# Cross-attention with a quantized feed-forward: reordering the opening, and how keys and queries are spread over the partitions

**Profiler page.** How to read it: one execution, slowest core, us unless ns; L and a number is a source line. 1 busy time by engine, 2 the same in 40 slices (tenths; PEclk the granted TensorE clock), 3 DMA queues, 4 the chain that set the end, 5 groups by cost and what they waited for, 6 DMA issues and landing times.

```text
span 281.1 us, 5977 instructions
## 1 busy us (share of the span) xinstructions
PE 222.7 (79%) x1994; PEld 183.4 (65%) x1994; DVE 200.6 (71%) x568; ACT 170.9 (61%) x464; POOL 136.6 (49%) x139
## 2 busy tenths in 40 slices
PE   4998879699998996999999997888399991002992
PEld 2667667578777875778777875667299990002991
DVE  6354864687876892877896786774845799998933
ACT  1255876577886874596776885874534598493010
POOL 0165397568998975687977968904000000000000
PEclk9999999899999997999999999999779997555898
DMA  6474476876476756466866465000000000000003
GB/s 175 110 233 152 129 170 176 301 153 182 140 171 161 259 123 174 113 167 176 278 154 160 116 151 160 2 0 2 0 2 0 1 3 0 0 0 0 0 0 117
DMA packets 17049, 31.02 MB, mean 110 GB/s; under 512 B 2440, under 2 KB 12152, under 8 KB 17020
## 3 DMA queue, kind: packets, MB, share of 16 engines
q1 hardware_dynamic: 16526, 30.49, 39.9%
q10 hardware_dynamic: 494, 0.16, 0.2%
HBM read 23.17 MB, written 7.47 MB: 109 GB/s over the span
## 4 chain that ended last, share of the span: by engine, by line
PE 55%; DVE 15%; issue 11%; ACT 6%; DMA 6%; SPq 3%; POOL 1%; DVEq 0%; ACTq 0%; POOLq 0%
PE bank L508 12%; PE bank L468 6%; PE bank L489 6%; PE bank L475 6%; PE bank L697 5%; PE bank L690 5%; PE bank L526 4%; PE bank L545 3%; ACT region_z L773 2%; DMA k_rows<-region_k 2%; PE bank L438 2%; DMA x_sb<-in_x 2%; DVE part L1155 2%; PE bank L462 2%; DMA region_z<-in_onehot 2%
## 5 line engine op out<-in xcount | busy, mean ns | idle before, releaser
L368 POOL TENSOR_TENSOR region_z<-region_bias,mask_add 100x722 f32<-100x722 f32 x64 | 95.8, 1515 | 27.2 <-DVE nmax L931 21.1
L773 ACT ACTIVATE region_z<-region_z,nmax 100x361 f32<-100x361 f32 x128 | 76.2, 598 | 11.3 <-DVE nmax L931 10.9
L508 PEld LDWEIGHTS bank<-ident_sb,region_z 100*121 100x121 f32 x384 | 55.9, 188 | 26.2 <-issue 16.8
L508 PE MATMUL bank<-ident_sb,region_z 100*121 100x100 f32 x384 | 64.8, 278 | 7.0 <-ACT region_z L773 4.4
L931 DVE CUSTOM_DVE_ANT_0 region_z<-bank,region_z 100x361 f32<-100x361 f32 x128 | 64.7, 522 | 5.4 <-PE bank L489 5.3
L489 PE MATMUL bank<-region_k,region_q 128*100 128x362 f32 x128 | 50.2, 395 | 10.2 <-issue 6.8
L940 DVE COPY region_v<-bank 121x300 f32<-121x300 f32 x64 | 30.0, 469 | 30.3 <-PE bank L508 30.3
L781 ACT COPY region_v<-bank 121x300 f32<-121x300 f32 x64 | 25.8, 403 | 24.9 <-PE bank L508 22.9
L697 PE MATMUL bank<-region_q,region_k 128*128 128x400 f32 x48 | 11.6, 378 | 26.0 <-DVE region_q L1190 26.0
L489 PEld LDWEIGHTS bank<-region_k,region_q 128*100 128x100 f32 x128 | 21.8, 170 | 12.8 <-issue 7.7
L690 PE MATMUL bank<-region_q,region_k 128*128 128x400 f32 x144 | 28.4, 359 | 0.0
(11 more groups left out here) (124 smaller groups left out, 334.9 us busy)
## 6 DMA issues: line engine op xcount, KB each, us to landing
region_k<-k_rows SPq DMA_DIRECT2D x28, 362.0 KB, 4.9
k_rows<-region_k SPq DMA_DIRECT2D x14, 362.0 KB, 4.5
region_c<-in_ctxT SPq DMA_DIRECT2D x8, 363.0 KB, 6.3
region_q<-q_rows SPq DMA_DIRECT2D x56, 50.0 KB, 2.1
region_bias<-rel_row SPq DMA_DIRECT2D x8, 282.0 KB
q_rows<-region_k SPq DMA_DIRECT2D x7, 200.0 KB, 2.1
x_sb<-in_x SPq DMA_DIRECT2D x4, 200.0 KB
out_y<-x_sb SPq DMA_DIRECT2D x4, 200.0 KB
```

What stands on the lines that cost most here:

```text
L368: nc.gpsimd.tensor_tensor(mbias[:, k % 4], bias_sb[:, 2 * p:2 * p + 2, :], mask_add[:, b:b + 1, :].to_broadcast([TQ, 2, TK]), ALU.add).the ...
L508: mm = nc.tensor.transpose(bk[0:KT, t * TQ:(t + 1) * TQ], prob[:, n % PSLOTS, t * KT:(t + 1) * KT], ident_sb[0:TQ, 0:TQ])
L773: nc.scalar.activation(prob[:, n % PSLOTS, 0:TK], prob[:, n % PSLOTS, 0:TK], ACT.Exp, bias=nmax[:, n % PSLOTS:n % PSLOTS + 1], scale=-1.0, ...
```

**Timings so far.**

| | us |
|---|---|
| median of 3 runs | 282.25 (279.63 to 283.61) |
| the profiled execution, its own time | 282.84 |
| its span in the profile | 281.1 |
| TensorE busy | 222.7 (79%) |
| VectorE busy | 200.6 (71%) |
| ScalarE busy | 170.9 (61%) |
| GpSimd busy | 136.6 (49%) |
| chain that ended last, TensorE / VectorE / issue / DMA | 55% / 15% / 11% / 6% |

**Reference program.**

```python
xn = layernorm(x)
q, k, v = heads(xn @ Wq.T), heads(ctx @ Wk.T), heads(ctx @ Wv.T)
s = einsum("bhqd,bhkd->bhqk", q, k) + rel_bias[:, bucket(k_pos - q_pos)]
p = softmax(where(mask, s, -1e9))
x = x + einsum("bhqk,bhkd->bqhd", p, v).reshape(B, T, 256) @ Wo.T
# feed-forward: 4-bit block-quantized weights, 16-bit activations, one scale over the whole tensor
g, u = qdq(z @ Wg.T), qdq(z @ Wu.T)          # z = qdq(layernorm(x))
x = x + qdq(qdq(g * sigmoid_u16(g)) * u) @ Wd.T
```

**Modification.**

- Identity table: an eight-fold table `picks` (20 slots of 64 columns) is zeroed by VectorE, and ScalarE copies the halves of the identity into it. One product with 128 of its columns writes all 128 output rows from the high parts, a second adds the low parts: two fp32r products for each pair of heads' keys, where there were four fp32 products of 32 output columns; the same for queries.
- Order: before the first score only key pairs 0 and 1 and the first queries are spread; pairs 2 and 3, the second queries and two of the value products stand between the first scores; pairs 4 to 7 and the third value product within the heads 0, 2, 4 and 6 of batch 0.
- Rows: the parts stand in another order (`emask` and the DRAM layout change with it), so that a batch's queries come back in four loads (eight before) and half its keys in one load (two before). A half's keys are stored in two stores, one for each part (one before).
- Loads: the value weights and batch 1's context are issued ahead of the relative-bias store; the one-hot table ahead of `rel_sb`. The mask of batch 0 is turned into a bias earlier on ScalarE.
- Warm products: 12 before the relative-bias product (5 before it and 4 behind it, before). Newton steps of the first normalization: 3 (4 before).

```diff
-        NEWTON = 4
-        K0_BANKS = (0, 1, 2, 7)
+        NEWTON = 3
+        K0_BANKS = (7, 2, 7, 5, 6, 6, 6, 6)
+        K0_STEPS, V0_STEP = (0, 2, 4, 6), 4
...
                 for s in range(2):
-                    for copy in range(2):
-                        for e in range(2):
-                            row = 64 * s + 32 * copy + DK * e
-                            heads = bass.AP(q_rows, (s * P + 64 * e) * KC * TQ, [[NP * TQ, DK], [1, NP * TQ]])
-                            sp.dma_start(qm[row:row + DK, u, e]..., heads).then_inc(qm_loaded[u], 16)
+                    for e in range(2):
+                        row = 64 * s + 32 * e
+                        heads = bass.AP(q_rows, (s * P + 64 * e) * KC * TQ, [[0, 2], [NP * TQ, DK], [1, NP * TQ]])
+                        sp.dma_start(qm[row:row + 32, u, e]..., heads).then_inc(qm_loaded[u], 16)
...
-                sp.dma_start(k_rows.ap()[m].rearrange("s p n -> p s n"), knat[:, m].bitcast(F32)).then_inc(k_stored[m], 16)
+                for s in range(2):
+                    sp.wait_ge((k_high, k_low)[s], KC * b + m + 1)
+                    sp.dma_start(k_rows.ap()[m, :, s].rearrange("e d g n -> e (d g) n"),
+                                 knat[:, m, s, :].bitcast(F32)).then_inc(k_stored[m], 16)
...
-                for copy in range(2):
-                    pairs = bass.AP(k_rows, m * 2 * P * TKE, [[GH * TKE, 64], [1, GH * TKE]])
-                    sp.dma_start(kst[64 * copy:64 * (copy + 1), u, GH * m:GH * (m + 1), :]..., pairs).then_inc(k_loaded[u][m], 16)
+                run = GH * TKE
+                pairs = bass.AP(k_rows, m * 4 * DK * run, [[0, 2], [run, 4 * DK], [1, run]])
+                sp.dma_start(kst[:, u, GH * m:GH * (m + 1), :]..., pairs).then_inc(k_loaded[u][m], 16)
...
+            sp.dma_start(wv_sb, wvT.rearrange("(c p) m -> p c m", p=P)).then_inc(loaded["wv"], 16)
+            load_ctx(1)
             sp.wait_ge(relrow_made, 1)
             sp.dma_start(rel_row.ap(), relrow_sb).then_inc(relrow_stored, 16)
-            sp.dma_start(wv_sb, wvT.rearrange("(c p) m -> p c m", p=P)).then_inc(loaded["wv"], 16)
             sp.wait_ge(relrow_stored, 16)
             load_bias(0)
             load_bias(1)
-            load_ctx(1)
...
             def spread_first_k(p):
...
-                for j in range(4):
-                    mm = nc.tensor.matmul(bank[K0_BANKS[p % 4]][32 * j:32 * (j + 1), 0:TKE], ident_sb[:, p % GH::GH],
-                                          knat[:, p // GH, j % 2, :].bitcast(F32), start=True, stop=True)
+                for s in range(2):
+                    mm = nc.tensor.matmul(bank[K0_BANKS[p]][:, 0:TKE], pick(PICK_K[s], p % GH), knat[:, p // GH, s, :],
+                                          start=(s == 0), stop=(s == 1))
...
-            keep_warm(5, bank[F_BANK])
+            keep_warm(12, bank[F_BANK])
             pe.wait_ge(loaded["rel"], 32)
             nc.tensor.matmul(bank[2][0:H, 0:NREL], rel_sb[:], onehot_sb, start=True, stop=True).then_inc(rel_made, 1)
-            keep_warm(4, bank[F_BANK])
...
-            for p in range(4):
-                spread_first_k(p)
+            spread_first_k(0)
             pe.wait_ge(q_high, 1)
             pe.wait_ge(q_low, 1)
-            for m in range(KC):
-                spread_first_q(m)
-            for p in range(4, NP):
-                spread_first_k(p)
+            spread_first_q(0)
+            pe.wait_ge(relrow_made, 1)
+            spread_first_k(1)
+            scores(0)
+            spread_first_q(1)
+            scores(1)
+            pe.wait_ge(k0_act, 1)
+            spread_first_k(2)
+            scores(2)
+            spread_first_k(3)
             pe.wait_ge(loaded["wv"], 16)
-            pe.wait_ge(q0_act, 2)
-            project_v(0, 0, bank[5])
-            pe.wait_ge(q0_dve, 2)
-            project_v(0, 1, bank[6])
...
-            for n in range(LEAD - 1):
-                scores(n)
-            pe.wait_ge(k0_dve, 4)
-            project_v(0, NT - 1, bank[5 + NT - 1])
-            scores(LEAD - 1)
+            pe.wait_ge(k_low, 2)
+            project_v(0, 0, bank[4])
+            scores(3)
+            pe.wait_ge(k0_act, 2)
+            project_v(0, 1, bank[7])
...
+                    if b == 0 and h in K0_STEPS:
+                        p = GH + K0_STEPS.index(h)
...
+                        spread_first_k(p)
+                    if b == 0 and h == V0_STEP:
+                        pe.wait_ge(q_high, b + 2)
+                        pe.wait_ge(q_low, b + 2)
+                        project_v(0, NT - 1, bk)
...
+            halves = ident_sb[:].rearrange("p (e r) -> p e r", e=2).unsqueeze(2).to_broadcast([P, 2, 2, DK * GH])
+            nc.scalar.copy(bass.AP(picks.tensor, picks.offset + DK * GH, [...]), halves).then_inc(picks_done, 1)
+            nc.scalar.copy(bass.AP(picks.tensor, picks.offset + 12 * DK * GH, [...]), halves).then_inc(picks_done, 1)
             keys_high(0, 0, bank[3])
+            mask_bias(0)
             copy_turned(0, bank[1])
+            queries_high(0, bank[Q0_BANKS[1]])
             keys_high(0, 1, bank[4])
-            queries_high(0, bank[Q0_BANKS[1]])
-            mask_bias(0)
...
+            nc.vector.memset(picks.bitcast(F32), 0.0).then_inc(fill_done, 1)
```

More of the change, by code:

```diff
@@ L68, in build @@
     q_rows = nc.dram_tensor("q_rows", [2, P, KC * TQ], F32, kind="Internal")
-    k_rows = nc.dram_tensor("k_rows", [KC, 2, P, TKE], F32, kind="Internal")
+    k_rows = nc.dram_tensor("k_rows", [KC, 2, 2, DK, GH, TKE], F32, kind="Internal")
     with ExitStack() as ctx:
@@ L81, in build @@
         ksize, nsize, qsize = 2 * NP * TKE, KC * 2 * TKE, 2 * KC * 2 * TQ
-        region_k = sb("region_k", [P, max(6 * FC * DM, ksize + nsize + qsize)], F32R)
+        ssize = 20 * DK * GH
+        region_k = sb("region_k", [P, max(6 * FC * DM, ksize + nsize + qsize + ssize)], F32R)
         msize = 2 * H * TQ
@@ L104, in build @@
         qnat = region_k[:, ksize + nsize:ksize + nsize + qsize].rearrange("p (u s n) -> p u s n", u=2, s=2)
+        picks = region_k[:, ksize + nsize + qsize:ksize + nsize + qsize + ssize].rearrange("p (n r) -> p n r", r=DK * GH)
+        PICK_K, PICK_Q = (1, 0), (12, 8)
         qm = region_q[:, 0:msize].rearrange("p (u e g n) -> p u e g n", u=2, e=2, g=NP)
@@ L168, in build @@
         q_made, q_high, q_low = sem("q_made"), sem("q_high"), sem("q_low")
-        warm_filled = sem("warm_filled")
+        warm_filled, picks_done = sem("warm_filled"), sem("picks_done")
         q0_made, q0_act, q0_dve = sem("q0_made"), sem("q0_act"), sem("q0_dve")
@@ L208, in build @@
         LEAD = 4
-        FILLS = 6
+        FILLS = 7
         ROOT_BITS = 1597463007.0
-        NEWTON = 4
-        K0_BANKS = (0, 1, 2, 7)
+        NEWTON = 3
+        K0_BANKS = (7, 2, 7, 5, 6, 6, 6, 6)
+        K0_STEPS, V0_STEP = (0, 2, 4, 6), 4
         Q0_BANKS = (5, 6)
@@ L261, in store_q @@
                 if b >= 2:
-                    sp.wait_ge(qm_loaded[(b + 1) % 2], 16 * 8 * q_loads(b - 1))
+                    sp.wait_ge(qm_loaded[(b + 1) % 2], 16 * 4 * q_loads(b - 1))
                 sp.dma_start(q_rows.ap().rearrange("s p n -> p s n"), qnat[:, b % 2].bitcast(F32)).then_inc(q_stored, 16)
@@ L270, in spread_q @@
                 for s in range(2):
-                    for copy in range(2):
-                        for e in range(2):
-                            row = 64 * s + 32 * copy + DK * e
-                            heads = bass.AP(q_rows, (s * P + 64 * e) * KC * TQ, [[NP * TQ, DK], [1, NP * TQ]])
-                            sp.dma_start(qm[row:row + DK, u, e].rearrange("p g n -> p (g n)").bitcast(F32), heads).then_inc(qm_loaded[u], 16)
+                    for e in range(2):
+                        row = 64 * s + 32 * e
+                        heads = bass.AP(q_rows, (s * P + 64 * e) * KC * TQ, [[0, 2], [NP * TQ, DK], [1, NP * TQ]])
+                        sp.dma_start(qm[row:row + 32, u, e].rearrange("p g n -> p (g n)").bitcast(F32), heads).then_inc(qm_loaded[u], 16)
@@ L277, in store_k @@
             def store_k(b, m):
-                sp.wait_ge(k_high, KC * b + m + 1)
-                sp.wait_ge(k_low, KC * b + m + 1)
                 if b >= 2:
-                    sp.wait_ge(k_loaded[(b + 1) % 2][m], 16 * 2 * q_loads(b - 1))
-                sp.dma_start(k_rows.ap()[m].rearrange("s p n -> p s n"), knat[:, m].bitcast(F32)).then_inc(k_stored[m], 16)
+                    sp.wait_ge(k_loaded[(b + 1) % 2][m], 16 * q_loads(b - 1))
+                for s in range(2):
+                    sp.wait_ge((k_high, k_low)[s], KC * b + m + 1)
+                    sp.dma_start(k_rows.ap()[m, :, s].rearrange("e d g n -> e (d g) n"),
+                                 knat[:, m, s, :].bitcast(F32)).then_inc(k_stored[m], 16)
@@ L284, in spread_k @@
             def spread_k(b, m):
                 u = b % 2
-                sp.wait_ge(k_stored[m], 16 * b)
+                sp.wait_ge(k_stored[m], 16 * 2 * b)
                 if b >= 2:
```

(121 more changed lines are left out.)

**Estimate beforehand.** The prediction took TensorE to bound the opening, before the first exponent at 25.05 us. From 282.25 us it took 6 for the opening and 1.5 for the queue, giving 274.7 us, range 269.5 to 279.5.

**Outcome.** Run time went up by 96.2%.

| | before | changed |
|---|---|---|
| median, us | 282.77 | 553.49 (552.73 to 555.23, 4 runs) |
| ratio to before | | 1.962, 95% interval 1.946 to 1.978 |
| profiled execution, its own time / span, us | 282.84 / 281.1 | 552.73 / 550.8 |

The change nearly doubles the time. Medians are of all runs of a kernel; ratios and their intervals are of its fast runs alone, those within 1.5% of its fastest. The page of the changed kernel: the 40 slices (clock and DMA share in tenths), the chain of work that ended last, and the DMA issues (KB each; the last figure, where there is one, is the median us to landing).

A forecast was written before the change was run, and what follows sets the result against it.

The forecast's parts named there:

- the price of the merged transfers: Queue of reloads: half as many query loads save 2.5 us of 5.12 us issue per batch, counted as 1 to 2 us.
- the later batches stay as they are: Batches after batch 1: they and the feed-forward part were forecast to stay unchanged.
- My case for no gain: Bias tables and masks keep transfer queues busy to about 25 us; earlier heads wait for batch 1, ending at 281 us.
- about 6 us from the opening: Opening, bound by TensorE: 1.2 us, 2.3 us and 2 to 3 us summed; first exponent near 17 us, 8 us earlier.
- warm products moved into idle time: Opening: four of nine warm products move ahead of the relative-bias product, 1.70 us, of which 1.2 counted.
- cheaper spreads of keys and queries: Opening: one-pass key and query products take 4 to 5 us together instead of 6.85, saving about 2.3 us.
- work moved into gaps: First batch: about 5 us of spreads and value products move between heads into some 4 us of gaps, gaining 2 to 3.
- a cheaper queue gains: Queue ahead of batch 1's key reload and x load: shorter query issue was to gain 1 to 2 us.

**Why the prediction was wrong.**

The forecast was 274.7 us (269.5 to 279.5) with 3 in 100 for slower; the kernel took 553.49 us.

**The cause.** The change let a batch's queries return in four loads for eight and half its keys in one load for two, and stored the keys by two halves. Each of these merged transfers has a dimension of size 2 outermost, and such a transfer ran on two of the 16 DMA engines: while they were waited for, the DMA share was 0.13 at 52 to 53 GB/s, where the same trip before ran at 0.72 and 192 GB/s. Cutting these transfers in two, with all else as changed, brought 553.49 down to 296.59 us; with the key stores alone left in their two halves the kernel took 351.5 us; merging only the key loads in the kernel before took it from 282.9 to 430.5 us. (The query loads were not tried alone.) This is what the page "DMA: Bandwidth & Descriptors" of the Trainium skill says (section "Why a DMA increments its semaphore by 16 and not by 1"): a transfer is split over the largest number of engines, at most 16, that divides the slowest dimension of both of its sides; the trace agrees, with 0.13 for 2/16.

**How it fills the time.** A batch's merged transfers move 4 x 181 + 2 x 724 + 4 x 100 = 2,572 KB, or 2.63 MB; at 53 GB/s that is 49.7 us. From batch to batch the query stores lie 57.1 us apart (87.45 to 372.98 us over five batches), against 21.5 us before (49.66 to 157.12 us). The rest I take to be the chain of store, load, store, load and the other transfers' shares on the same two engines; it was not measured apart. TensorE waits with the others, and its granted clock falls to 0.50 in the waits, the lower of its two levels (1.2 of 2.4 GHz).

**The step that failed: the price of the merged transfers.** The forecast was that half as many query loads save 2.5 us of issue in the queue, counted as 1 to 2 us, and that the later batches stay as they are. I priced transfers by their count and put a change in their time to land at nothing. In the kernel before, a half's keys landed 4.5 us after their store and 4.9 us after their load was issued, but in a form with 128 or 64 rows outermost; the diff changed just that, and from batch to batch it cost 57.1 us for 21.5. Nor did the queue get shorter by what I counted: batch 1's four loads held it for 5.13 us as eight had for 5.12 us (a later batch's for 3.11 to 3.83 us, eight for 3.56 to 4.74), and issuing a key store went from 0.38 to 4.40 us in the median. My case for no gain, bias tables and masks that keep the queue busy, had the right place, batch 1's keys, and the wrong mechanism, with 281 us for 553.

**The other term failed too: about 6 us from the opening.** The forecast added up 1.2 us for warm products moved into idle time, 2.3 us for cheaper spreads of keys and queries and 2 to 3 us for work moved into gaps. The opening alone, with the old reloads, took 284.4 against 284.1 us (ratio 1.005, 0.996 to 1.013). In the changed kernel's trace the first exponent came at 20.42 us (25.05 before; I expected 17), and the fifteenth at 41.03 us (40.54 before): the work moved in between the heads took back all of the start, and in three more traces of the new opening the fifteenth came at 40.98 to 43.69 us (39.07 to 40.54 in three of the old). The spreads were mis-sized: 16 key products took 5.64 us and 16 query products 4.00, together 9.6 us where I had 4 to 5 and the old ones took 6.85, so this term cost 2.8 us and saved nothing (some of the new ones ran at the lower clock). An eight-product query spread took 2.05 us, 0.26 us a product and not 0.1; its weight loads alone were busy for 1.95 of them, and I had priced a product by its columns only. The gaps were mis-sized too: of the 4.1 us that TensorE was idle from 23 to 46 us before, 1.7 are the one wait ahead of batch 1's first score. And TensorE's granted clock, 1.00 in the whole opening before, stood at 0.50 from 18 to 21 us after stretches in which the engine had been busy 2.33 to 2.90 of each 3 us (start:end, us; busy us of TensorE, its weight loads, VectorE, ScalarE, GpSimd; clock, DMA share, GB/s):

```profile
6.00:9.00 3.00, 2.33 (x6) 0.79 (x6) 2.55 (x16) 1.14 (x3) 0.00 (x0) 1.00 0.99 328
9.00:12.00 3.00, 2.45 (x16) 1.93 (x16) 1.03 (x3) 1.36 (x3) 0.73 (x1) 1.00 0.16 49
12.00:15.00 3.00, 2.63 (x13) 2.42 (x12) 0.90 (x2) 1.05 (x3) 0.63 (x1) 1.00 0.65 175
15.00:18.00 3.00, 2.90 (x14) 2.66 (x13) 0.56 (x2) 1.08 (x2) 3.00 (x3) 0.73 0.61 193
18.00:21.00 3.00, 3.00 (x10) 2.78 (x10) 2.53 (x8) 1.40 (x4) 2.35 (x3) 0.50 0.66 242
```

All four traces of the new opening have some microseconds at 0.50 and none of three of the old. What made the clock fall is not shown: the old opening has a stretch, 3 to 6 us, with TensorE busy for 0.36 us, and its clock stayed at 1.00. How the lost 6 us divide between the slower products, the clock and the moved work was not tried.

**What was right.** Score products of later batches do wait for the queue, and each issue ahead of the key loads counts: with the key stores of the kernel before cut into four, two more microseconds a half on the queue made the kernel 19 us slower over seven batches. That a cheaper queue gains was not shown, only that a dearer one loses; the diff made it dearer. The 14 us that stayed when all merged transfers were cut are put down to the same thing, as the stores then were four a half; this is argued from that run and the one with the opening alone, and was not tried in the changed kernel.

**What to carry to other kernels.**

When a diff merges transfers, write down the outermost dimension of both sides before counting issues: a repeat or a pair in front (`[[0, 2], ...]`, `[2][64][n]`) turned a 16-engine transfer into a two-engine one here, at little over a quarter of the rate (52 to 53 against 192 GB/s). In a profile, look for a DMA share that sits at a small fixed fraction (0.13) while every compute engine is idle and transfers are waiting: here that was the shape of the transfers, not a lack of bandwidth. An earlier first result is a gain only if the work moved behind it finds gaps; compare a later head, not the first.

**What the runs showed of the hardware that was not expected.**

- A few transfers on two engines slow others that were not changed: with only the key loads merged, a key store's median landing went from 4.5 to 14.6 us and the context's from 6.3 to 17.0 us. Not all of them: the query loads stayed at 2.0 us (2.1 before).
- The queue that issues is held as well: with merged transfers outstanding, issuing one key store took 4.40 us in the median and up to 13.93 us, where 0.38 us was the median before.
- A wait can cost more than its own length: with each half's key store of the kernel before cut into four, the four value products behind a wait for keys of 3.12 us ran at a granted clock of 0.50 and took 1.91 us, four such products before it 1.02 us at 1.00. Over the run the waits ahead of the score products grew by 12.9 us and TensorE's busy time for the same products by 6.5 us.
